# Feed-forward of a transformer layer: where VectorE normalises the rows two batches ahead, and where ScalarE loads its Gelu table

**Trace summary.** The page is one execution under the profiler, slowest core; times in us unless marked ns, Lnnn a source line. Parts: engine busy times, 40 slices in busy tenths (PEclk is TensorE's granted clock), DMA queues, the critical chain, the costliest instruction groups (busy, mean ns, idle before and its releaser), DMA issues.

```text
span 960.1 us, 24251 instructions
## 1 busy us (share of the span) xinstructions
PE 899.4 (94%) x6920; PEld 802.5 (84%) x6920; DVE 619.0 (64%) x2752; ACT 627.0 (65%) x2110; POOL 683.6 (71%) x896
## 2 busy tenths in 40 slices
PE   4887978999999999999999999999998989999996
PEld 1555657899999989999998998999987889999996
DVE  2268645676766766766766766766777666666664
ACT  1336656777877777777777777778766645555553
POOL 2016547888888888888888889888888366666662
PEclk9559988999999999999999999999999999999999
DMA  8900010000000000000000000000003011111111
GB/s 274 251 0 1 0 30 9 2 8 0 5 5 0 5 5 0 5 5 0 5 0 5 5 0 5 5 0 5 5 1 105 12 55 55 55 50 46 44 40 39
DMA packets 23534, 27.61 MB, mean 29 GB/s; under 512 B 2016, under 2 KB 20528, under 8 KB 23248
## 3 DMA queue, kind: packets, MB, share of 16 engines
q1 hardware_dynamic: 22656, 26.68, 9.3%
q10 hardware_dynamic: 816, 0.54, 0.2%
q0 software_dynamic: 32, 0.03, 0.1%
HBM read 22.99 MB, written 4.26 MB: 28 GB/s over the span
## 4 chain that ended last, share of the span: by engine, by line
PE 70%; POOL 12%; issue 6%; DVE 6%; SPq 2%; ACT 2%; DMA 1%; POOLq 0%; DVEq 0%; ACTq 0%
PE bank L579 17%; PE bank L605 9%; PE bank L590 8%; PE bank L423 5%; PE bank L425 5%; PE bank L424 5%; PE bank L558 3%; PE bank L559 3%; PE bank L564 3%; PE bank L565 3%; PE bank L560 3%; POOL f_out L1538 2%; POOL f_gate L1535 2%; POOL h_m L1482 1%; PE bank L509 1%
## 5 line engine op out<-in xcount | busy, mean ns | idle before, releaser
L1470 POOL TENSOR_TENSOR probs<-probs,row_inv 128x256 f32<-128x256 f32 (+1 forms) x256 | 209.7, 840 | 39.2 <-DVE row_inv L923 31.5
L1241 ACT ACTIVATE probs<-scored,row_min 128x128 f32<-128x128 f32 (+1 forms) x512 | 226.1, 445 | 1.5 <-DVE row_min L897 0.3
L895 DVE CUSTOM_DVE_ANT_0 scored<-bank,mask_pad 128x128 f32<-128x128 f32 x256 | 73.2, 286 | 119.5 <-issue 108.3
L1251 ACT ACTIVATE pt<-bank 128x384 f32<-128x384 f32 x128 | 63.0, 492 | 123.8 <-PE bank L590 123.8
L579 PE MATMUL bank<-key_t,query 128*128 (+2 forms) x512 | 109.4, 337 | 1.5 <-POOL query L1460 1.5
L1458 POOL TENSOR_TENSOR query<-pe_rot,pe_cos 64x256 f32<-64x256 f32 x128 | 92.7, 725 | 24.0 <-ACT query L1231 18.3
L1455 POOL TENSOR_TENSOR pe_rot<-pe_rot,rope 128x256 f32<-128x256 f32 x128 | 95.8, 748 | 18.2 <-DVE pe_rot L908 14.8
L897 DVE CUSTOM_DVE_ANT_0 scored<-bank,mask_pad 128x256 f32<-128x256 f32 x256 | 107.4, 420 | 0.0
L590 PE MATMUL bank<-ident,probs 128*128 128x128 f32 x768 | 105.2, 273 | 1.5 <-DVE pt L916 1.0
L579 PE MATMUL bank<-key_sw,query 128*128 (+2 forms) x512 | 104.8, 327 | 0.0
L590 PEld LDWEIGHTS bank<-ident,probs 128*128 128x128 f32 x768 | 90.3, 141 | 17.3 <-POOL probs L1470 5.3
(11 more groups left out here) (170 smaller groups left out, 2753.0 us busy)
## 6 DMA issues: line engine op xcount, KB each, us to landing
x_sb<-in_L_attn_hidden_states SPq DMA_DIRECT2D x4, 1024.0 KB, 12.7
mod_h<-mod_rows SPq DMA_DIRECT2D x16, 256.0 KB, 3.4
out_x<-f_out SPq DMA_DIRECT2D x16, 256.0 KB, 2.1
key_t<-in_L_attn_wo SPq DMA_DIRECT2D x1, 2048.0 KB, 17.9
mod_g<-mod_rows SPq DMA_DIRECT2D x16, 128.0 KB, 2.9
gate_a<-mod_rows SPq DMA_DIRECT2D x16, 128.0 KB, 2.9
qn_t<-in_L_ffn_w SPq DMA_DIRECT2D x2, 1024.0 KB, 7.1
qn_t<-in_L_wmod SPq DMA_DIRECT2D x1, 1536.0 KB, 10.2
```

The source lines that it names most:

```text
L895: v.tensor_tensor_reduce(out=o[:, 0:P], in0=s[:, 0:P], in1=mask_pad[:, P:2 * P], scale=-SCALE, scalar=3.0e38, op0=ALU.add, op1=ALU.min, ac ...
L1241: last = a(probs[:, p % 2, j, c], scored[:, p % 2, j, c], ACT.Exp, scale=-1.0, bias=row_min[:, p % 2, n:n + 1], accum_out=row_sum[:, p % 2 ...
L1470: last = g.tensor_tensor(part, part, inv[:, :, t:t + 1].broadcast_to([P, 2, n]), ALU.mult)
```

**Old kernel.**

- time, median of 3 runs: 960.65 us (960.62 to 961.43)
- the profiled execution: time, span: 961.9 us, 960.1 us
- TensorE busy: 899.4 us, 94%
- VectorE busy: 619.0 us, 64%
- ScalarE busy: 627.0 us, 65%
- GpSimd busy: 683.6 us, 71%
- first products of `down(0)`: at 755.74 us of the span
- last products of the feed-forward: just before 952.87 us

**Computes.**

```python
x = L0_attn_hidden_states                      # (16, 256, 256), float32
...                                            # adaLN modulation, attention; x gets the gated attention
h = _layernorm(x, axis=-1) * (1 + cb) + sb
x = x + gb * _L0_ffn_ref(h, router_weight, router_bias, w1, b1, w2, b2)

def _L0_ffn_ref(hidden_states, ...):           # per batch: 256 rows of 256; K equals the row count
    scores = einsum('bsd,d->bs', hidden_states, router_weight) + router_bias[0]
    top_scores, indices = top_k(scores, K)
    weights = sigmoid(top_scores)
    h = gelu(selected @ w1 + b1)               # 256 -> 1024
    processed = h @ w2 + b2                    # 1024 -> 256
    return hidden_states + scatter(processed * weights)
```

**Patch.** Two places change their order; no instruction is added or dropped. In `products`, `normed2(b + 2)` goes from between `split_act(b, 1)` and `split_act(b, 2)` to behind `split_h(b + 1)`. On ScalarE, the small Gelu activation, which brings the table load with it, goes from behind the last two roundings of the attention output to between them.

```diff
@@ products(b), VectorE
                 if not last_batches(b, 2):
                     variance(b + 2)
                 split_act(b, 1)
-                if not last_batches(b, 2):
-                    normed2(b + 2)
                 split_act(b, 2)
                 split_act(b, 3)
                 if not last_batches(b, 1):
                     split_h(b + 1)
+                if not last_batches(b, 2):
+                    normed2(b + 2)
@@ end of the attention, ScalarE
-            for half in range(2):
-                round_o(B - 1, NG - 1, half)
+            round_o(B - 1, NG - 1, 0)
             a(warm[:, :], half_neg[:, 0:1], ACT.Gelu_apprx_tanh)
+            round_o(B - 1, NG - 1, 1)
             leave(act, "scalar")
```

**Effect.** Faster: a run takes 1.5% less time than it did.

The changed kernel takes 946.59 us (median of 4 runs, 945.69 to 946.99) against 960.78 us of the kernel before, timed beside it (4 runs, 960.62 to 961.43). The ratio is 0.9854, 95% interval 0.9838 to 0.9869: faster by 14.2 us. In the profiled executions the span goes from 960.1 to 945.2 us.

The account below looks back on a forecast made before the run. The prediction took the feed-forward to be bound by a cycle through GpSimd's root, VectorE and TensorE. 12 to 14 us there plus about 1.4 us for the table load gave 13.5 to 15.5 us less: 946.0 us, range 943.3 to 950.5.

Parts of the forecast that it names:

- TensorE alone takes about 11.7 us for a batch: Feed-forward: with the third and fourth low parts right after Gelu, TensorE sets the pace, saving 0.8 to 0.9 us a batch.
- About 2 us more where the ring starts: First batches of the feed-forward: about 2 us saved beyond the gain in each of 12 batches.
- the ring: Feed-forward cycle: GpSimd's root, VectorE's normalising, third low part, TensorE's products, mixing, next root; 12.62 us a batch.
- The table load, put where ScalarE waits for TensorE: Ahead of the first Gelu: the 1.28 us load leaves the chain, about 1.4 us with the small activation.
- The normalised rows come 2.5 us later: Feed-forward, ahead of GpSimd's shift: rows some 2.5 us later, covered by as much GpSimd idle time.
- the rest of the ring: After the move: GpSimd's output and root, then normalising, score, mixing; estimated at 10 us, under TensorE's 11.7 us.
- In all 13.5 to 15.5 us less: Whole kernel: 12 to 14 us from the feed-forward plus about 1.4 us from the table load.
- The strongest way to a slower end: Feed-forward: score and mixing overlap GpSimd's scaling, both stretch, over 12.62 us a batch, near 966 us; slower 0.03.

**Why the prediction was right, and which step was mis-sized.**

The main cause is the wait for GpSimd's reciprocal root in front of the third low part on VectorE: TensorE waited 12.2 us for that in the feed-forward. Moving the normalising behind the low parts alone brought the kernel to 947.03 us (ratio 0.9859, 0.9838 to 0.9880). Leaving VectorE's order as it was, and having GpSimd make the root and scale the rows ahead of its output work, brought it to 946.58 us (0.9856, 0.9840 to 0.9873). Both run the steady step at 11.76 us, with TensorE busy all the time, against 12.61 us before. The forecast was 946.0 us, within 943.3 to 950.5; the kernel took 946.59 us.

- **TensorE alone takes about 11.7 us for a batch, so 0.8 to 0.9 us are to be had in each of 12.** Right: the step fell by 0.85 us, 10.17 us in 12 steps.
- **About 2 us more where the ring starts.** This is the step that was mis-sized: the change gained about 1.1 us there. The two profiled executions differ by 2.63 us, but about 1.5 us of that is a stretch at half of TensorE's clock, told below; against the kernel with only the table load moved, which shows no such stretch, the two steps fell from 26.30 to 25.19 us. What was left out is a price of the move. From batch 1 to batch 2 the kernel now takes 13.42 us, before 12.12. The root of that batch comes early (0.60 us of wait before), so little was to be gained, and the moved normalising falls into a backlog of VectorE ahead of gating, scoring and mixing. The Gelu of the next batch, which follows the scores on ScalarE, starts 1.43 us later against the row transposes (7.08 against 5.65 us), and TensorE waits for the first two low parts of that batch:

```profile
766.70 0.19 PEld L423 LDWEIGHTS bank<-wq_hl,act_hi 128*128 128x128 f32 x1 [0.97 <-DVE act_lo L1027]
768.73 0.19 PEld L423 LDWEIGHTS bank<-wq_hl,act_hi 128*128 128x128 f32 x1 [0.55 <-DVE act_lo L1027]
```

  (the weight loads of the kernel after). With GpSimd reordered in place of VectorE the same step takes 12.13 us. The gain is in the next batch, 15.70 us before and 11.77 after: the wait of 2.38 us is gone there, and so are the 1.5 us of the clock.
- **The table load, put where ScalarE waits for TensorE, gives about 1.4 us.** The size was right: 1.50 us between the first rounding and the first transposes of the stage. Moved alone, it took 958.61 us beside 959.36 (ratio 0.9993, 0.9981 to 1.0005), so the timing by itself cannot tell it from nothing, and the trace has to.
- **The normalised rows come 2.5 us later, and GpSimd has the slack; the rest of the ring takes about 10 us, with over 1.5 us of slack.** Right in kind. Against the row transposes VectorE starts them 2.4 us later, and GpSimd's idle time ahead of its shift fell from 42.4 to 17.6 us in 14 waits. From the end of one mixing to the end of the next, in one step of the kernel after, GpSimd's shift, output and root (823.14 to 829.95 us) and VectorE's normalising, scoring and mixing (831.02 to 834.91) make 10.7 us, and the slack is 1.07 us, less than estimated.
- **In all 13.5 to 15.5 us less.** The terms as they were stated add up to less: 12 times 0.8 to 0.9 us and 2 us make 11.6 to 12.8 us, not 12 to 14, and 13.0 to 14.2 us with the table load. As the traces have them, the terms are 10.2, 1.1 and 1.5 us, together 12.8 us, at the low end of what the timed ratio allows (12.6 to 15.6 us). The timed gain was 14.2 us. That the forecast came within 0.6 us of the time is in part luck: the mis-sized step and the sum both erred upward, and the profiled gain of 14.9 us holds 1.5 us of the clock and 0.65 us from ahead of the first changed instruction.
- **The strongest way to a slower end: work on VectorE and GpSimd that now overlaps is stretched, and their ring becomes longer than the step.** The stretching is real. In the kernel after VectorE needs 9.57 us for what took 8.3 us, and the shift on GpSimd 1.88 us for 1.44. It took slack and no time, since the ring stayed under TensorE's 11.76 us. How close this danger was showed when the root alone was put ahead of GpSimd's output work: there the stretched third low part came late, and the kernel took 963.30 us (1.0037, 1.0022 to 1.0052).

That stretching has a rule behind it in the Trainium skill, SBUF — State Buffer, section Who interferes with whom: VectorE and GpSimd share a pair of ports, and when a VectorE instruction with two SBUF inputs meets a GpSimd instruction that reads SBUF, whichever started first keeps the pair and the other waits until it has finished. By that rule the trace agrees: with the root alone early, GpSimd's output sum ended at 823.10 us, and TensorE got the third low part, begun at 821.89 us and 0.6 us of work when alone, at 823.71 us.

**What to carry to other kernels.**

An instruction that waits for another engine also holds back everything behind it in its own engine's order. Put such an instruction behind the work that the bottleneck needs first, or make what it waits for come earlier; the gain ends where the bottleneck runs at its own pace, which a stretch without the wait already shows. When engine work is shifted in time, ask what it will run beside: the same two low parts took 1.29 us on VectorE in the kernel before and 2.91 us next to GpSimd's output work, and that decided here whether an earlier root was a gain or a loss. Look at the start of a ring by itself, too: its first step can have another limit than the steady one, and here the move cost 1.3 us in it.

**What the runs showed of the hardware.**

**TensorE's clock fell to half after one idle gap, and after another of the same length it did not.** The kernel before, 0.7 us after TensorE resumed from 2.38 us of idle time (columns of the stretches' view; the clock stands third from the end):

```profile
774.50:777.80 3.30, 3.30 (x17) 3.30 (x16) 1.71 (x6) 0.30 (x1) 1.42 (x2) 0.50 0.13 39
```

The kernel with only the table load moved, in the same place of the work, 0.7 us after the end of 2.40 us of idle time:

```profile
772.30:775.60 3.30, 3.30 (x30) 3.30 (x29) 2.45 (x9) 0.29 (x1) 1.44 (x2) 1.00 0.12 40
```

At 0.50 of the clock, which is the level of 1.2 GHz, the 3.3 us count 17 matmuls; at 1.00, the level of 2.4 GHz, they count 30. The step of that batch took 15.70 us in the first and 14.19 us in the second, 1.5 us apart. Nothing in the change asks for this, and about 1.5 us of the 14.9 us between the two profiled spans are of this kind. How many of the timed executions of the kernel before had the dip is not known: 16 of them spread over 957.54 to 961.72 us, but most of that needs no dip, since the first of the last two roundings of the attention output, ahead of which the kernels have the same instructions, started anywhere from 744.77 to 748.06 us in the profiled executions of the seven kernels.

**A table load cost its own 1.28 us here.** In the kernel after the rounding ends at 748.01 us, the load starts at 748.03 and the small activation at 749.33. The Trainium skill, ScalarE: Activation LUTs, section What ACT_TABLE_LOAD costs, gives about 1283 ns for the load, which the trace confirms, and with a drain some 2.66 us for a switch of tables. No such drain shows in this trace; the measured cost, 1.30 us from the start of the load to the small activation, decides. Moving the pair was worth 1.5 us.
